# One-hots of a graph network on the vector engine: tile by tile with a key per partition, sums 38 columns wide

## The chip, the cores and the metric

The kernel runs on one core of a Trainium2 chip. The metric is the device time of one execution in microseconds. A core has a tensor engine (PE; its weight loads are listed as PEld), a vector engine (DVE), an activation engine (ACT), GpSimd (POOL) and a sync engine (SP) that issues transfers; each works through its own queue in order and waits for others by semaphores.

## The reference

A graph of 3125 nodes and 103125 edges, sorted by receiver. A message-passing network of two steps runs on it, then two rounds of a mean over neighbours (SAGE):

```python
n = _ln(_mlp(node_feat, ...)); e = _ln(_mlp(edge_feat, ...))
for s in range(2):
    ce = concatenate([e, n[senders], n[receivers]])
    e = e + _ln(_mlp(ce, edge weights of s))
    agg = segment_sum(e, receivers, num_segments=3125)
    n = n + _ln(_mlp(concatenate([n, agg]), node weights of s))
x = _layernorm(x + _mlp(n, decoder))
# then, for h = x and h = relu(conv(x)):
#   conv(h) = (segment_sum(h[src], dst) / max(deg, 1)) @ W_l + b + h @ W_r
x = _layernorm(x + conv(relu(conv(x))))
```

Features are 64 wide inside the network and 16 outside.

## The kernel before

Edges go in 101 chunks (NCH) of 1024, each of them 8 tiles (TILES) of 128 edges: an edge lies on a partition, a tile's features along the row. Pass p = 0 encodes the edges and does step 0, pass p = 1 does step 1 and also counts pairs for the SAGE rounds. Both are unrolled loops over the chunks in `edge_phase`, written out per engine; in one body an engine works on several chunks (`chunk(c, k, u, d)` gives the one d ahead).

POOL gathers the senders' rows of a chunk from a table in HBM with eight indirect DMAs (L585) into one of two slots; before the first of a chunk it waits for the indices and for `rows_in`, PE's reading of the slot's last use. PE transposes them (L1011), adds the receivers' part (L1018) and the edges' product (L1030); ACT applies SiLU (L754); PE does the second product (L987, L990); ACT squares (L759); DVE sums the squares (L1518) and takes the inverse root in 11 small dependent steps (L1344 to L1349, `inverse_sqrt`). A list of other work, `between` or `fill`, is put between these steps, one item after each. DVE then normalises (L1523), and PE can begin the next second product, which waits for that. In p = 0 the list holds `make_e1` (L1530), `receivers_one_hot` (L1507) and `sums_one_hot` (L1512); in p = 1 it holds the eight `tile` functions (L1493), and `sums_one_hot` comes after the normalising.

The sum over receivers uses that a half chunk touches at most WIN = 38 consecutive nodes. `sums_one_hot` makes for each edge a row of WCOLS = 64 floats that is 1 where the column is the receiver's number relative to the half's base (`rel_em`), for all eight tiles in one TENSOR_TENSOR against `iota`, into one of two `ohe_ring` slots. `seg` multiplies (L1051): the edges' 64 features are the weights, the one-hot of the tile is the moving operand, and `ps_seg` takes the result; in p = 0 a product with ones (L1057) counts the edges. `add_up` (L1547) adds the 38 used columns to `agg`.

In p = 1 `pair_one_hots` makes two one-hots per chunk. `lo_rows` copies the chunk's keys into `now_key` (L1482) and makes the low one, 8 tiles of 128 columns of bf16 over the low seven bits of the sender's number, in one TENSOR_TENSOR (L1484). `tile` makes the wide one tile by tile, 950 columns against `pair_iota` with a key per partition (L1493). PE multiplies the two (L971, `count_pairs`) and ACT evacuates the counts (L745).

In about half of the chunks a body also does one step of a node block (`node_step`, `node_z`, `new_x1`): small products, an inverse root and additions that go from engine to engine. On DVE they come after `sums_one_hot` of the same body. A second branch (`g` = 1) for graphs without these bounds isn't run here.

Of the kernel before, what the change touches and what calls it, by code (L numbers as in the profile page):

```python
# [12 lines left out]
P = 128  # L13
HALF = 512
CHUNK = 2 * HALF
TILES = CHUNK // P
# [4 lines left out]
WIN = 38  # L21
# [1 line left out]
RUN = 256  # L23
PROWS = PARTS * D_NODE
SROWS = D + PROWS
WCOLS = 64
SWEEP = 256
NT = -(-N_NODES // P)
NPAD = SWEEP * -(-NT * P // SWEEP)
# [43 lines left out]
def build(nc, I, out):  # L73
# [4 lines left out]
    with ctx:  # L78
        def sb(name, shape, dt=f32):
            return ctx.enter_context(nc.sbuf_tensor(name, shape, dt))  # L80
# [13 lines left out]
        def bc(ap, shape):  # L94
            return ap.to_broadcast(shape)
# [85 lines left out]
        idx_ring = [sb(f"idx_ring{u}", [P, TILES], i32) for u in range(DEPTH)]  # L181
        idxd_ring = [sb(f"idxd_ring{u}", [P, TILES], i32) for u in range(DEPTH)]
        prw_ring = [sb(f"prw_ring{u}", [WROWS, 2, D], bf16) for u in range(DEPTH)]
        now_key = [sb(f"now_key{q}", [P, TILES]) for q in range(2)]


        set_words = SPAN * PAIRS // 2
# [4 lines left out]
        def part(words, dt=f32, rows=P):  # L192
# [12 lines left out]
        ohf_ring = [part(CHUNK // 2, bf16, WROWS) for u in range(DEPTH)]  # L205
        ohe_ring = [part(TILES * WCOLS).rearrange("p (t w) -> p t w", t=TILES) for u in range(DEPTH)]
        e0_ring = [part(HALF) for u in range(DEPTH)]
# [4 lines left out]
        dst_em, rel_em, key_em = (part(NCH * TILES) for i in range(3))  # L212
        iota = part(PAIRS)
# [30 lines left out]
        pair_oh = [w.bitcast(bf16).rearrange("p (t k) -> p t k", t=GROUP)  # L244
                   for w in (words[:, 2 * HALF:2 * HALF + GROUP * PAIRS // 2], pair_words)]
        pairs_out = [words[:, (6 + q) * HALF:(6 + q) * HALF + PAIRS // 2].bitcast(bf16) for q in range(2)]
        lo_oh = [e0_ring[q].bitcast(bf16).rearrange("p (t l) -> p t l", t=TILES) for q in range(2)]
        pair_iota = h_buf[0][:, 0:PAIRS // 2].bitcast(f16)
        lo_em = dst_em
# [30 lines left out]
        sums = "idx_in0 idx_in1 gathered0 gathered1 seg added swept_oh"  # L280
        block_only = " ".join(n for n in names.split()
                              if not n.startswith(("attr", "enc", "e1_out", "blk_zt", "blk_e1")))
        counting = " e1_in0 e1_in1 src_in keyed now lo pair_oh paired halved out0 out1"
        PH = [sems(f"p{p}", (names, block_only + counting, sums, sums)[p]) for p in range(4)]
        edges_done = sem("edges_done")

# [925 lines left out]
        def _(dve):  # L1212
            v = nc.vector
# [263 lines left out]
            def pair_one_hots(c, k, u):  # L1477

                s, q = PH[1], u % 2

                def lo_rows():
                    v.tensor_copy(now_key[q][:, :], key_em[:, c * TILES:(c + 1) * TILES]).then_inc(s["now"], 1)  # L1482
                    wait(dve, s["paired"], 2 * c - 2)
                    v.tensor_tensor(lo_oh[q], bc(iota[:, 0:P].unsqueeze(1), [P, TILES, P]),  # L1484
                                    bc(lo_em[:, c * TILES:(c + 1) * TILES].unsqueeze(2), [P, TILES, P]),
                                    ALU.is_equal).then_inc(s["lo"], 1)

                def tile(t):
                    g, i = divmod(t, GROUP)
                    if i == 0:  # L1490
                        wait(dve, s["paired"], 2 * c - 1 + g)
                        dve.wait_ge(s["now"], c + 1)
                    ins = v.tensor_scalar(pair_oh[g][:, i, :], pair_iota, now_key[q][:, t:t + 1], None, ALU.is_equal)  # L1493
                    if i == GROUP - 1:
                        ins.then_inc(s["pair_oh"], 1)

                return [lo_rows] + [lambda t=t: tile(t) for t in range(TILES)]

            def edge_phase(p, g):
                s = PH[p]  # L1500
# [8 lines left out]

                def sums_one_hot(c, k, u):  # L1510

                    v.tensor_tensor(ohe_ring[u], bc(iota[:, 0:WCOLS].unsqueeze(1), [P, TILES, WCOLS]),  # L1512
                                    bc(rel_em[:, bass.ds(c * TILES, TILES)].unsqueeze(2), [P, TILES, WCOLS]),
                                    ALU.is_equal).then_inc(s["ohe"], 1)

                def variance(i, sq, done, c):
                    dve.wait_ge(sq, c + 1)
# [350 lines left out]
```

## Time and profile before

| | us |
|---|---|
| median of 3 runs | 2561.8 |
| lowest, highest | 2554.0, 2564.4 |
| the profiled run's own time | 2561.3 |
| its span | 2559.1 |

The profile is one execution. A group of instructions is given with its busy time and the mean duration of one; the duration runs from the start to the end as recorded, and the next instruction of an engine may start before that end, so what one costs an engine is read from start to start in the timeline. The chain of waits is followed back from the last instruction, at each step to what released it. "issue" is time for which no wait accounts.

### The profile page before, as it was taken

To read this page: it belongs to the slowest core of one execution; us is meant where nothing else is said; L and a number is where in the kernel's file an instruction comes from. 1 tells how busy PE (TensorE), PEld (TensorE's weight loads), DVE (VectorE), ACT (ScalarE), POOL (GpSimd) and SP (SyncE) were. 2 spreads that over 40 slices of the span, in tenths; PEclk is the share of its full clock that TensorE was granted. 3 is DMA by queue.
4 is the path that set the end of the run, shared out by engine and by line. 5 is a ranking of instruction groups with operands and counts; after the bars stand their busy time and mean duration, and the time that the engine had idled before them with its cause. 6 is when DMAs were issued, how large, how long until landed. Compare 5 with 4: busy or idle time off the path is not lost.

```text
span 2559.1 us, 46231 instructions
## 1 busy us (share of the span) xinstructions
PE 2114.1 (83%) x14169; PEld 1311.2 (51%) x14169; DVE 1689.0 (66%) x5470; ACT 636.4 (25%) x1117; POOL 1655.7 (65%) x1628
## 2 busy tenths in 40 slices
PE   8798899999898998984788878788778788777676
PEld 5465566666665665662444444444444444444436
DVE  5476566676575675664787768878778777777212
ACT  2233233333233332320222222222222122222111
POOL 1677767777777777653777767777767767764000
PEclk9999999999899999985888988889889888889756
DMA  2333233333232332322333333333333333321804
GB/s 60 83 87 79 75 82 85 80 85 88 69 93 75 84 83 75 83 59 64 93 96 93 94 82 98 88 92 95 87 93 95 81 91 96 82 64 39 336 20 172
DMA packets 217807, 228.72 MB, mean 89 GB/s; under 512 B 127661, under 2 KB 139054, under 8 KB 216130
## 3 DMA queue, kind: packets, MB, share of 16 engines
q1 hardware_dynamic: 162226, 170.94, 20.3%
q0 software_dynamic: 51712, 53.06, 11.3%
q8 instruction: 118, 1.93, 0.3%
q10 hardware_dynamic: 3616, 1.69, 0.3%
q14 instruction: 135, 1.11, 0.1%
HBM read 173.12 MB, written 52.41 MB: 88 GB/s over the span
## 4 chain that ended last, share of the span: by engine, by line
PE 39%; DVE 20%; POOL 15%; DMA 11%; issue 10%; ACT 2%; DVEq 1%; SPq 0%; ACTq 0%; POOLq 0%
POOL arena L585 15%; PE ps_y L990 8%; DMA arena<-send_tab,idx_ring 6%; DVE arena L1493 5%; DMA idx_ring<-in_src_em 4%; PE ps_pre L1030 4%; PE ps_seg L1051 3%; PE ps_zt L971 3%; PE ps_pre L1011 3%; PE ps_y L987 2%; DVE arena L1523 2%; DVE arena L1512 2%; DVE rstd_buf L1349 2%; PE ps_zt L998 2%; PE ps_pre L1018 2%
## 5 line engine op out<-in xcount | busy, mean ns | idle before, releaser
L585 POOL DMA_INDIRECT arena<-send_tab,idx_ring x1616 | 1642.6, 1016 | 686.4 <-issue 493.0
L1518 DVE TENSOR_REDUCE var_buf<-arena 128x8 f32<-128x520 f32 x303 | 209.6, 693 | 370.2 <-ACT arena L759 370.1
L754 ACT ACTIVATE arena<-ps_pre,packed 128x512 f32<-128x512 f32 x303 | 208.5, 688 | 896.1 <-PE ps_pre L1030 603.5
L1493 DVE TENSOR_SCALAR arena<-arena,now_key 128x950 bf16<-128x950 f16 x808 | 382.3, 480 | 10.4 <-PE ps_zt L971 5.3
L1051 PEld LDWEIGHTS ps_seg<-arena 128*64 128x64 f32 x4848 | 292.9, 146 | 185.0 <-issue 179.2
L990 PE MATMUL ps_y<-w_bd,arena 128*128 128x128 f32 x2424 | 387.0, 308 | 0.0
L990 PEld LDWEIGHTS ps_y<-w_bd,arena 128*128 128x128 f32 x2424 | 325.3, 209 | 77.5 <-issue 77.5
L1051 PE MATMUL ps_seg<-arena 128*64 128x64 f32 x4848 | 335.8, 236 | 0.2 <-DVE agg L1547 0.2
L759 ACT ACTIVATE arena<-ps_y 128x512 f32<-128x512 f32 x303 | 181.0, 597 | 507.7 <-PE ps_y L990 505.9
L1030 PE MATMUL ps_pre<-arena,packed 128*128 128x512 f32 x404 | 265.0, 742 | 3.2 <-ACT arena L765 3.2
L1011 PE MATMUL ps_pre<-ident,arena 128*128 128x128 f32 x808 | 144.9, 309 | 147.4 <-DMA arena<-send_tab,idx_ring 147.4
L1547 DVE TENSOR_TENSOR agg<-agg,ps_seg 128x76 f32 (+1 forms) x404 | 84.5, 209 | 184.9 <-PE ps_seg L1051 132.7
L1523 DVE TENSOR_TENSOR arena<-ps_y,rstd_buf 128x512 f32<-128x512 f32 x303 | 200.2, 688 | 7.0
L1011 PEld LDWEIGHTS ps_pre<-ident,arena 128*128 128x128 f32 x808 | 106.0, 159 | 188.9 <-issue 163.7
L971 PE MATMUL ps_zt<-arena 128*128 128x494 bf16 (+1 forms) x800 | 175.6, 372 | 0.0
L987 PE MATMUL ps_y<-b_rows,ones_bf 3*128 3x512 bf16 x303 | 125.6, 415 | 42.8 <-DVE arena L1523 32.7
L971 PE MATMUL ps_pre<-arena 128*128 128x494 bf16 x408 | 154.6, 379 | 0.0
L971 PE MATMUL ps_y<-arena 128*128 128x456 bf16 x408 | 147.6, 362 | 0.0
L1512 DVE TENSOR_TENSOR arena<-arena 128x512 f32<-128x512 f32 x202 | 138.0, 683 | 0.0
L1484 DVE TENSOR_TENSOR arena<-arena 128x1024 bf16<-128x1024 f32 x101 | 123.0, 1218 | 0.0
L971 PEld LDWEIGHTS ps_zt<-arena 128*128 128x128 bf16 x800 | 80.4, 100 | 78.1 <-issue 6.8
L1530 DVE SCALAR_TENSOR_TENSOR arena<-ps_zt,packed,arena 128x512 f32<-128x512 f32 x101 | 76.5, 757 | 65.9 <-PE ps_zt L998 64.3
(207 smaller groups left out, 2175.5 us busy)
## 6 DMA issues: line engine op xcount, KB each, us to landing
arena<-rel_dram SPq DMA_DIRECT2D x202, 228.0 KB
arena<-pairs_dram SPq DMA_DIRECT2D x9, 3087.5 KB, 15.1
arena<-send_tab,idx_ring POOLq DMA_INDIRECT x1616
e_dram<-arena SPq DMA_DIRECT2D x101, 256.0 KB
arena<-e_dram SPq DMA_DIRECT2D x101, 256.0 KB
pairs_dram<-arena SPq DMA_DIRECT2D x88, 237.5 KB
prw_ring<-recv_parts SPq DMA_DIRECT2D x404, 14.2 KB
arena<-pairs_dram SPq DMA_DIRECT2D x2, 2375.0 KB, 8.3
```

The lines of the kernel that those rows point to most:

```text
L585: nc.gpsimd.indirect_dma_start(out=ring[u][:, t, :], out_offset=None, in_=tab, in_offset=bass.IndirectOffsetOnAxis(ap=idx_ring[u][:, t:t + ...
L754: nc.scalar.activation(h_buf[i], ps_pre[i][:, :], ACT.Silu, bias=bias).then_inc(h, 1)
L759: nc.scalar.activation(sq_buf[i][:, :, 0:D], y_bank(i)[:, :].rearrange("p (t d) -> p t d", d=D), ACT.Square, scale=D ** -0.5).then_inc(sq, 1)
L971: last = mm(pair_bank(q, bk)[:, 0:hi - lo], lo_oh[q][:, t, :], pair_oh[g][:, i, lo:hi], start=t == 0, stop=t == TILES - 1)
L990: last = mm(y_bank(i)[:, j * P:(j + 1) * P], h_buf[i][:, j * P:(j + 1) * P], w1_bd[w][:, :], start=False, stop=j == J - 1)
L1011: last = mm(ps_pre[1][:, j * P:(j + 1) * P], ring[u][:, 2 * j:2 * j + 2, :].rearrange("p t d -> p (t d)"), ident[:, :], is_transpose=ring ...
L1030: mm(ps_pre[1][:, :], w_e[p][:, :], e, start=False, stop=True).then_inc(s["blk_pre"], 1)
L1051: last = mm(ps_seg[at:at + rows, 2 * hf * WCOLS:(2 * hf + 1) * WCOLS], z, ohe_ring[u][:, t, :], start=j == 0, stop=j == J - 1)
L1493: ins = v.tensor_scalar(pair_oh[g][:, i, :], pair_iota, now_key[q][:, t:t + 1], None, ALU.is_equal)
L1512: v.tensor_tensor(ohe_ring[u], bc(iota[:, 0:WCOLS].unsqueeze(1), [P, TILES, WCOLS]), bc(rel_em[:, bass.ds(c * TILES, TILES)].unsqueeze(2), ...
L1518: v.tensor_reduce(out=var_buf[:, i * TILES:(i + 1) * TILES], in_=sq_buf[i][:, :, :], axis=AX.X, op=ALU.add).then_inc(done, 1)
L1523: v.tensor_tensor(z[:, :, :], y_bank(i)[:, :].rearrange("p (t d) -> p t d", d=D), bc(rstd_buf[:, i * TILES:(i + 1) * TILES].unsqueeze(2), ...
```

## The change

`sums_one_hot` (both passes) makes the one-hot with eight TENSOR_SCALARs, one per tile, each with its column of `rel_em` as a key per partition, and WCOLS is 38 and no longer 64: each tile's one-hot, and each half's columns in `ps_seg`, are 38 wide. `lo_rows` makes the low one-hot with eight TENSOR_SCALARs against `pair_iota` (float16). The copy of the keys into `now_key`, its buffers and its semaphore are gone, and `tile` reads `key_em` at its place. The semaphores that tell of the finished one-hots are raised by the last of each eight.

```diff
-WCOLS = 64
+WCOLS = WIN
...
-        now_key = [sb(f"now_key{q}", [P, TILES]) for q in range(2)]
...
                 def lo_rows():
-                    v.tensor_copy(now_key[q][:, :], key_em[:, c * TILES:(c + 1) * TILES]).then_inc(s["now"], 1)
                     wait(dve, s["paired"], 2 * c - 2)
-                    v.tensor_tensor(lo_oh[q], bc(iota[:, 0:P].unsqueeze(1), [P, TILES, P]),
-                                    bc(lo_em[:, c * TILES:(c + 1) * TILES].unsqueeze(2), [P, TILES, P]),
-                                    ALU.is_equal).then_inc(s["lo"], 1)
+                    for t in range(TILES):
+                        last = v.tensor_scalar(lo_oh[q][:, t, :], pair_iota[:, 0:P],
+                                               lo_em[:, c * TILES + t:c * TILES + t + 1], None, ALU.is_equal)
+                    last.then_inc(s["lo"], 1)
...
                         wait(dve, s["paired"], 2 * c - 1 + g)
-                        dve.wait_ge(s["now"], c + 1)
-                    ins = v.tensor_scalar(pair_oh[g][:, i, :], pair_iota, now_key[q][:, t:t + 1], None, ALU.is_equal)
+                    ins = v.tensor_scalar(pair_oh[g][:, i, :], pair_iota,
+                                          key_em[:, c * TILES + t:c * TILES + t + 1], None, ALU.is_equal)
...
                 def sums_one_hot(c, k, u):
 
-                    v.tensor_tensor(ohe_ring[u], bc(iota[:, 0:WCOLS].unsqueeze(1), [P, TILES, WCOLS]),
-                                    bc(rel_em[:, bass.ds(c * TILES, TILES)].unsqueeze(2), [P, TILES, WCOLS]),
-                                    ALU.is_equal).then_inc(s["ohe"], 1)
+                    for t in range(TILES):
+                        last = v.tensor_scalar(ohe_ring[u][:, t, :], iota[:, 0:WCOLS],
+                                               rel_em[:, c * TILES + t:c * TILES + t + 1], None, ALU.is_equal)
+                    last.then_inc(s["ohe"], 1)
```

## Rows read from the trace of the kernel before

**Rows 1.** The page's first part: busy time, share and instructions of each engine.
```profile
PE 2114.1 (83%) x14169; PEld 1311.2 (51%) x14169; DVE 1689.0 (66%) x5470; ACT 636.4 (25%) x1117; POOL 1655.7 (65%) x1628
```

**Rows 2.** Busy time by stretch: length, then PE, PEld, DVE, ACT, POOL.
```profile
115.00:1160.00 1045.00, 955.15 (x7697) 642.26 (x7697) 677.59 (x2036) 332.49 (x521) 752.73 (x776) 0.96 0.31 80
...
1205.00:2360.00 1155.00, 923.26 (x5095) 512.25 (x5096) 885.94 (x2985) 244.10 (x428) 846.01 (x793) 0.88 0.33 87
```

**Rows 3.** The gathers' line over the trace (min/median/max ns), then as group per pass.
```profile
L585 POOL DMA_INDIRECT arena<-send_tab,idx_ring x1616: 938/944/3046, 64.9 to 2338.9; - x180
...
L585 POOL DMA_INDIRECT arena<-send_tab,idx_ring x775 | 750.6, 969 | 267.0 <-issue 228.2 <-PE ps_pre L1018 29.0 <-DMA idx_ring<-in_src_em 9.8
...
L585 POOL DMA_INDIRECT arena<-send_tab,idx_ring x792 | 844.0, 1066 | 291.6 <-issue 251.4 <-PE ps_pre L1018 38.3 <-DMA idx_ring<-in_src_em 1.8
```

**Rows 4.** Timeline of DVE and PE, p = 0: start, duration (us), engine, line, operation.
```profile
384.10 0.68 DVE L1512 TENSOR_TENSOR arena<-arena 128x512 f32<-128x512 f32 x1
384.71 0.16 DVE L1348 SCALAR_TENSOR_TENSOR newton_t<-newton_t,var_buf 128x16 f32<-128x16 f32 x1
...
387.13 0.38 PE L987 MATMUL ps_y<-b_rows,ones_bf 3*128 3x512 bf16 x1 [0.17 <-DVE arena L1523]
...
393.14 0.68 DVE L1512 TENSOR_TENSOR arena<-arena 128x512 f32<-128x512 f32 x1
```

**Rows 5.** Waits (total us, times, longest): p = 0 first, then p = 1.
```profile
PE ps_pre L1011 <- DMA arena<-send_tab,idx_ring: 34.6, 35, 2.4
...
PE ps_pre L1011 <- DMA arena<-send_tab,idx_ring: 93.0, 40, 4.1
```

**Rows 6.** Chain, shares by line: 115:1160, 1450:1545, 2205:2345, then 1205:1450, 1545:1625 us.
```profile
by line: POOL arena L585 20.5%; issue 12.9%; PE ps_y L990 12.8%; DMA arena<-send_tab,idx_ring 8.5%; DMA idx_ring<-in_src_em 4.9%; PE ps_zt L998 4.2%; PE ps_y L987 3.7%; DVE arena L1523 3.2%; DVE arena L1512 2.8%; DVE rstd_buf L1349 2.6%; PE
...
by line: DVE arena L1493 18.3%; PE ps_pre L1030 8.8%; PE ps_y L990 7.9%; PE ps_zt L971 7.8%; PE ps_seg L1051 7.6%; issue 4.9%; DVE arena L1523 4.4%; PE ps_pre L1011 4.2%; DVE arena L1512 3.2%; DVE rstd_buf L1349 2.6%; PE ps_pre L1018 2.5%; 
...
by line: DVE arena L1493 16.7%; PE ps_pre L1030 9.7%; PE ps_seg L1051 8.8%; PE ps_zt L971 8.2%; PE ps_y L990 6.2%; issue 4.9%; PE ps_pre L1011 4.6%; DVE arena L1523 4.0%; DVE arena L1512 3.4%; PE ps_pre L1018 2.9%; PE ps_pre L971 2.4%; DVE 
...
by line: POOL arena L585 27.9%; DMA arena<-send_tab,idx_ring 14.6%; issue 10.7%; DMA idx_ring<-in_src_em 9.9%; PE ps_pre L1030 5.7%; PE ps_pre L971 5.3%; PE ps_y L971 4.9%; PE ps_seg L1051 4.3%; PE ps_y L990 4.3%; ACT arena L745 3.0%; PE ps
...
by line: PE ps_zt L971 15.4%; POOL arena L585 14.7%; DMA arena<-send_tab,idx_ring 10.3%; PE ps_seg L1051 8.5%; PE ps_pre L1030 8.1%; issue 6.6%; PE ps_y L990 6.6%; DMA idx_ring<-in_src_em 5.2%; ACT arena L745 4.6%; PE ps_pre L1011 4.0%; PE 
```

**Rows 7.** Timeline of DVE: instructions with a key per partition and their followers.
```profile
22.51 0.87 DVE L1251 TENSOR_SCALAR arena<-extra,base_f 112x512 bf16<-112x512 f32 x2
23.30 0.35 DVE L1275 CAST base_i<-ps_node 1x202 int32<-1x202 f32 x1
...
67.42 0.28 DVE L1314 TENSOR_SCALAR w_ag<-packed 128x128 f32<-128x128 f32 x1
67.61 0.24 DVE L1315 TENSOR_SCALAR w_ag<-packed 64x64 f32<-64x64 f32 x1
```

**Rows 8.** Timeline of POOL and DVE, p = 1; last, L1493's group on the page.
```profile
1240.37 0.18 DVE L1482 COPY now_key<-arena 128x8 f32<-128x8 f32 x1
1240.44 1.22 DVE L1484 TENSOR_TENSOR arena<-arena 128x1024 bf16<-128x1024 f32 x1
1240.88 1.60 POOL L585 DMA_INDIRECT arena<-send_tab,idx_ring  x1 [0.30 <-DMA idx_ring<-in_src_em]
...
1247.68 0.46 DVE L1493 TENSOR_SCALAR arena<-arena,now_key 128x950 bf16<-128x950 f16 x1
1248.06 0.15 DVE L1347 TENSOR_TENSOR newton_t<-rstd_buf 128x8 f32<-128x8 f32 x1
...
L1493 DVE TENSOR_SCALAR arena<-arena,now_key 128x950 bf16<-128x950 f16 x808 | 382.3, 480 | 10.4 <-PE ps_zt L971 5.3 <-PE ps_y L971 3.8
```

**Rows 9.** Timeline of PE: weights rows*columns, then the moving operand.
```profile
313.17 1.10 PE L929 MATMUL ps_node<-packed,hn 64*128 64x64 f32 x8
...
383.71 0.97 PE L1051 MATMUL ps_seg<-arena 128*64 128x64 f32 x16
...
1490.85 1.06 PE L952 MATMUL ps_node<-packed,tabn 64*128 64x16 f32 x8
```

More of the change, by code:

```diff
@@ L282, in build @@
                               if not n.startswith(("attr", "enc", "e1_out", "blk_zt", "blk_e1")))
-        counting = " e1_in0 e1_in1 src_in keyed now lo pair_oh paired halved out0 out1"
+        counting = " e1_in0 e1_in1 src_in keyed lo pair_oh paired halved out0 out1"
         PH = [sems(f"p{p}", (names, block_only + counting, sums, sums)[p]) for p in range(4)]
```

## The prediction

> **What bounds the kernel now.** I read the busy line first: PE is busy 83% of the span, DVE 66%, POOL 65%; none is full [rows 1]. Then the busy time by stretch: the edge pass p = 0 runs from 115 to 1160 us and the pass p = 1 from 1205 to 2360 us, together 2200 of 2559.1 us, for 101 chunks each: 10.4 us and 11.5 us per chunk [rows 2]. What the change touches lies in these passes.
>
> Two loops take turns in setting the pace. One is POOL's: eight gathers per chunk at a median of 944 ns, each followed by an idle 0.30 us that no wait explains (the time of issuing the next), so at least 8 x 1.25 = 10.0 us per chunk. In p = 0 a gather takes 969 ns in the mean, in p = 1 1066 ns [rows 3]. The other is the loop PE, ACT, DVE, PE: second product, square, variance, Newton steps with other work between them, normalise, next second product. In a stretch where nothing else holds it, it needs 9.0 us (L1512 at 384.10 and again at 393.14), and PE starts the next second product after a wait of 0.17 us on L1523 [rows 4]. The waits show both: POOL waits for PE's rows_in 29.0 us in p = 0 and 38.3 us in p = 1 [rows 3], PE waits for gathers 34.6 us (35 times) and 93.0 us (40 times) [rows 5]. The two are close to a tie, which matters below.
>
> The chain of waits says how much of each pass hangs on the instruction that the change rewrites. Over p = 0 L1512 holds 2.8% of 1045 us, 29 us; at 0.60 us apiece (next paragraph) that is 49 of 101 chunks. In p = 1 it stands in five stretches of node steps, with 3.2% of 95 us in the first and 3.4% of 140 us in the last; the three between have 330 us with about 3.5%: 19 us in all, or 32 chunks. Between these stretches POOL, its gathers and their indices lead the chain, as from 1205 to 1450 us [rows 6]. L1484 is in none of these lists.
>
> **The sums' one-hots, both passes.** Removed: one TENSOR_TENSOR of 512 elements; the next DVE instruction starts 384.71 - 384.10 = 0.61 us after it [rows 4]. Added: eight TENSOR_SCALARs of 38 elements with a key per partition. No such short one stands in the trace, so I take the start-to-start times of instructions of this kind without a wait between them. L1251 (512 float elements in, key per partition) runs twice in 23.30 - 22.51 = 0.79 us, 0.395 each; L1314 (128 elements) holds the engine for 67.61 - 67.42 = 0.19 us [rows 7]. The line through both has 0.12 us fixed and 0.53 ns per element; 38 elements come to 0.14 us, eight to 1.14 us. The change is +0.54 us per chunk where 0.60 was. Bounds: the fixed part could overlap in a series, as it does for the COPY of L1482, after which the next starts in 0.07 us [rows 8]: 8 x 0.07 = 0.56, no change. Above, if short ones are no shorter than L1314: 8 x 0.19 = 1.52, +0.9 us. I take 0.14, as the two rows are the same kind and L1251 is a pair back to back.
>
> The Trainium skill (VectorE: DVE Perf Modes, on the TRN2 errata) has another price: 58 cycles plus the elements over the mode's factor, which for 38 elements in a mode of two is 77 cycles, 80 ns by that page's clock, 0.64 us for eight. By it the sum would lose nearly its whole loss; it is the second rival. L1314's 0.19 us lies above what the same formula gives for 128 elements (127 ns).
>
> **The senders' low one-hots, p = 1 only.** Removed: L1482 (0.07 us to the next start) and L1484, 1.22 us long; the next can start some 0.08 us before its end, as after L1512 (0.68 long, 0.61 to the next): 1.14. Together 1.21 us [rows 8]. Added: eight of 128 two-byte elements. L1493 (950 elements of two bytes, same kind) takes 0.38 us to the next start, so with 0.12 fixed 0.27 ns per element: 0.155 us, eight 1.24 us [rows 8]. Upper bound by L1314: 1.5 us; lower 8 x 0.07 = 0.56 us. I take +0.03 us, and as L1484 is not in the chain's lists it weighs little: it has the cover of the waits for seg and square. The dropped wait on the copied keys was met anyway. Reading the keys at their place costs nothing more.
>
> **The columns, 64 to 38.** PE does 16 products into ps_seg per half in p = 0, 0.97 us with the tail [rows 9]. Each has its own weight load, and rows tell which of the two sets the spacing: eight instructions with 128 weight columns take 1.10 us at 64 moving columns and 1.06 at 16 [rows 9]. A quarter of the columns saves 0.04 us in eight, 5 ns apiece, tail included. With 64 weight columns and 64 moving ones load and product are in the same balance, so 38 moving columns wait for the load. I take 0; lower bound, if the product set the spacing alone, 26/64 of it (third rival). The addition L1547 reads the same 76 elements.
>
> **POOL.** A gather that starts while one of the removed instructions runs is held: the gather at 1240.88 starts 0.44 us into L1484 and takes 1.60 us, not 0.94 [rows 3, 8]. A start comes every 1.25 us, so it meets L1484 in 1.14/1.25 of the chunks and waits on average half of it: 0.52 us; L1512 likewise 0.60/1.25 x 0.30 = 0.14 us. That is 0.66 of the 0.98 us per chunk by which p = 1's gathers exceed 944 ns, which fits. The new series holds a start for one short instruction at most, if others can get in between; mean 0.07 us per series (two in p = 1). Gathers in L1493's series are not held for the whole series: with 3.6 us of it per chunk, all excess of p = 1 is 0.98. So POOL's own pace gains 0.66 - 0.14 = 0.5 us per chunk in p = 1 and 0.14 - 0.07 = 0.07 in p = 0. It counts only where POOL leads: outside the five stretches of p = 1 a third to two thirds of the chain is POOL's (27.9 + 14.6 + 10.7 + 9.9% from 1205 to 1450 us, 14.7 + 10.3 + 6.6 + 5.2% from 1545 to 1625 [rows 6]), half of 590 us, some 26 chunks: -13 us; about 41 chunks in p = 0: -3 us. Ends: 0, and -50 - 7 if every chunk gained.
>
> **What of DVE's part lies on the path.** In the 81 chunks of the chain +0.54 us would be +44 us. Some of them follow a point where POOL has been held up; there the loop runs at 9.0 us against POOL's 10.0 and has 1 us to give, so 0.54 is hidden. The waits of POOL are few and short, and per stretch about three of nine chunks are such: I keep 37 and 26 chunks, 63 x 0.54 = +34 us. In chunks that POOL paces, PE's wait of about 1 us for the gather hides it (without this cover it would cost 0.54 there too). Queued behind the longer series on DVE are normalise in p = 0 (PE's second product waits for it) and, in p = 1, the node steps' zn, n_fm and x1, for which PE stands idle at the head of its queue; these are part of the 63.
>
> **Sum.** +34 (sums' one-hots) + 1 (low one-hots) - 16 (POOL) + 0 (columns) = +19, and +3 as a POOL gather holds up DVE's series in turn (L1493 has a mean of 480 ns where it takes 0.46 undisturbed [rows 8], 4% more; 0.05 us per series x 63 chunks): +22 us. The profiled run took 2561.3 us (span 2559.1), the median is 2561.8; the forecast is **2583 us**, +0.9%.
>
> **Rivals.**
> 1. Faster, by POOL alone: DVE's extra time is hidden in the tie everywhere but in a third of the 63 chunks (+11), and POOL gains in most chunks since the loop follows it (-43 of the 57). 2530 us. For it: the excess in p = 1 is large and the loop's 9.0 us is far under 11.5. Against: the chain spends 565 us of p = 1 in stretches led by DVE and PE. It decides if the extra time per chunk stays under the 1 us by which PE waits for gathers. 17%.
> 2. The short instructions overlap as the COPY does (0.08 us each): sums +0.04 x 63 = +3, low one-hots -0.5 us mostly covered, POOL -16. 2548 us. Against: L1251's pair. The rule of the Trainium skill's page on VectorE would end here too, by 80 ns apiece. 20%.
> 3. The columns do count: the chain holds PE L1051 with 7.6% and 8.8% in two node stretches of p = 1 [rows 6]; 8% of the whole pass is 92 us, and 26/64 of that -37. 2583 - 37 = 2546 us. Against: rows 9. 5%.
> 4. Slower still: all 81 chunks count and short instructions cost 0.19 (+0.9 x 81 = +73), POOL gains 10: 2624 us. Also if back-to-back short instructions keep POOL out for the whole series. 10%.
> The forecast has the other 48%, with a range of its own of 2572 to 2605 us.
>
> **Chances and range.** A measurement can tell about 0.5%, 13 us. Slower by more: forecast's 45 of 48 and rival 4, and little else: 0.55. Within: 3 of the forecast, about half of rivals 2 and 3 with some of 1: 0.22. Faster: 0.23. The range for eight in ten reaches from 2538 to 2615 us.
>
> **What would show it.** L1512's group in the new profile: eight times the count, spacing of 0.14 us (0.08 for rival 2, 0.19 for 4). L1051: same spacing per product, 0.97 us per 16 (0.7 for rival 3). Gathers in p = 1: mean about 1000 ns, down from 1066, no more of 1.6 us. PE's waits for L1523 and the node steps grow by 0.5 us where they stood; PE's waits for gathers shrink. p = 0 ends some 20 us later, p = 1 is nearly as long as before. I am wrong if p = 0 doesn't lengthen: then the extra DVE time had cover that the chain doesn't show, or wasn't there.

## The result, and the profile after

The changed kernel takes 2600.68 us (median; 2584.05 to 2609.66) where the one before took 2561.53 in the same comparison: a ratio of 1.0143, with a 95% interval of 1.0112 to 1.0175. The profiled run took 2605.37 us, its span is 2603.3 us and its mean granted clock 0.875, against 2561.3, 2559.1 and 0.891. The forecast was 2583, its range 2538 to 2615.

Some lines have moved up by one or two: the gathers are L584, the low one-hots L1483, the pair one-hots L1491, the products into ps_seg L1050; the sums' one-hots stay L1512 and the normalisation L1523. First the busy line of the page and its chain by engine, which before had POOL with 15% and DVE with 20%, and three of its groups (busy us, mean ns | idle before, and for whom).

```profile
PE 2120.6 (81%) x14169; PEld 1324.6 (51%) x14169; DVE 1819.5 (70%) x7490; ACT 635.8 (24%) x1117; POOL 1581.0 (61%) x1628
...
PE 47%; DVE 34%; issue 7%; POOL 4%; DMA 4%; ACT 2%; DVEq 1%; ACTq 0%; SPq 0%; POOLq 0%
...
L1512 DVE TENSOR_SCALAR arena<-arena 128x38 f32<-128x38 f32 x1616 | 270.3, 264 | 0.0
...
L986 PE MATMUL ps_y<-b_rows,ones_bf 3*128 3x512 bf16 x303 | 129.9, 429 | 139.1 <-DVE arena L1523 136.4
...
L1483 DVE TENSOR_SCALAR arena<-arena 128x128 bf16<-128x128 f16 x808 | 146.2, 272 | 0.0
```

Against [rows 1] DVE is busy 130 us more and POOL 75 us less, and the chain has gone from POOL to DVE and PE. The windows of the two passes, columns as in [rows 2]:

```profile
115.00:1160.00 1045.00, 928.95 (x7479) 627.43 (x7479) 714.46 (x2647) 327.10 (x512) 742.55 (x775) 0.94 0.30 79
1205.00:2360.00 1155.00, 911.08 (x4946) 509.86 (x4946) 938.61 (x4185) 238.12 (x417) 783.07 (x796) 0.85 0.34 89
```

The granted clock is lower in both, 0.94 for 0.96 and 0.85 for 0.88, and fewer products fit into the same time. The windows are the same stretches of time for both kernels, though p = 1 begins 28 us later in the changed one (first gather at 1211 us, not 1183), so its window holds the start of the pass and ends before its last gathers. The gathers, as in [rows 3]: the line over the whole trace, the group of p = 0 and that of p = 1.

```profile
L584 POOL DMA_INDIRECT arena<-send_tab,idx_ring x1616: 938/944/1685, 65.2 to 2375.5; - x180
...
L584 POOL DMA_INDIRECT arena<-send_tab,idx_ring x774 | 740.2, 956 | 300.6 <-issue 232.3 <-PE ps_pre L1017 66.7 <-DMA idx_ring<-in_src_em 1.5
...
L584 POOL DMA_INDIRECT arena<-send_tab,idx_ring x796 | 783.2, 984 | 419.1 <-issue 252.0 <-PE ps_pre L1017 96.3 <-DMA idx_ring<-in_src_em 70.8
```

A gather takes 984 ns in p = 1 for 1066, and POOL now waits for PE: 66.7 us for 29.0 in p = 0, 96.3 for 38.3 in p = 1. What [rows 5] showed the other way round, PE's waits for gathers, has shrunk, in p = 0 to a single wait of 0.5 us (total us, times, longest; p = 0, then p = 1). Of the 57.3 us in p = 1 19.7 are the first wait of the pass, which in the kernel before lies ahead of the window, so 38 us stand against the 93.0 there:

```profile
PE ps_pre L1010 <- DMA arena<-send_tab,idx_ring: 0.5, 1, 0.5
...
PE ps_pre L1010 <- DMA arena<-send_tab,idx_ring: 57.3, 20, 19.7
```

The timeline of the place of [rows 4], with products of [rows 9] that follow it:

```profile
387.48 0.80 PEld L1050 LDWEIGHTS ps_seg<-arena 128*64 128x64 f32 x16 [0.76 <-issue]
387.49 0.92 PE L1050 MATMUL ps_seg<-arena 128*64 128x38 f32 x16
387.85 1.41 DVE L1512 TENSOR_SCALAR arena<-arena 128x38 f32<-128x38 f32 x8
389.04 0.21 DVE L1347 SCALAR_TENSOR_TENSOR newton_t<-newton_t,var_buf 128x16 f32<-128x16 f32 x1
...
391.56 0.38 PE L986 MATMUL ps_y<-b_rows,ones_bf 3*128 3x512 bf16 x1 [0.95 <-DVE arena L1523]
...
397.62 1.31 DVE L1512 TENSOR_SCALAR arena<-arena 128x38 f32<-128x38 f32 x8
```

The series holds DVE for 389.04 - 387.85 = 1.19 us, where one instruction held it for 0.61. PE stands 0.95 us at the head of its queue for the normalisation, where it stood 0.17, and from one series to the next it takes 9.77 us, not 9.04. Sixteen products take 0.92 us for 0.97, and their weight loads 0.80 of it.

Last, the chain by line from 115 to 1160 us and from 1450 to 1545 us, as the first two of [rows 6]:

```profile
by line: PE ps_y L989 21.9%; issue 10.0%; DVE arena L1512 9.3%; PE ps_zt L997 7.2%; PE ps_y L986 6.6%; DVE arena L1523 5.2%; DVE rstd_buf L1348 4.2%; PE ps_pre L1010 3.6%; DVE newton_t L1346 3.5%; DVE newton_t L1347 3.4%; DVE arena L1506 3.
...
by line: DVE arena L1491 17.5%; PE ps_zt L970 9.0%; PE ps_y L989 8.4%; PE ps_pre L1029 8.1%; PE ps_seg L1050 7.8%; DVE arena L1512 5.5%; PE ps_pre L1010 3.7%; PE ps_pre L970 3.3%; PE ps_y L970 3.0%; DVE arena L1523 2.9%; issue 2.8%; PE ps_y
```

The gathers led p = 0 with 20.5%; they are gone from the head of the list, and L1512 has 9.3% of 1045 us, 97 us, or 81 chunks at 1.20 us, where it had 49.

To compare kernels I take the length of a pass from its first to its last gather in the timeline (POOL issues 808 in each). Between kernels whose code for a pass is the same, this length agreed within 9 us, so differences of that size say nothing. The lengths come from one profiled run each, the ratios from all runs; the profiled run of `low_only` took 2537.81 us, 15 more than its median, and that of `after_moved` 2599.19, 14 more. "Clock" is the granted clock from 1205 to 2360 us.

```
kernel          p=0    p=1   clock   ratio to before (95% interval)
before         1066   1156   0.88    1
after          1089   1164   0.85    1.0143 (1.0112 to 1.0175)
sums_only      1087   1192   0.84    1.0275 (1.0220 to 1.0330)
low_only       1066   1130   0.89    0.9842 (0.9792 to 0.9892)
cols_only      1051   1180   0.84    1.0060 (1.0025 to 1.0095)
after_moved    1082   1172   0.85    1.0097 (1.0059 to 1.0134)
series64       1104   1141   0.87    1.0100 (1.0073 to 1.0128)
const_key      1058   1143   0.87    0.9929 (0.9894 to 0.9963)
series_p0      1090   1178   0.84    1.0162 (1.0116 to 1.0207)
series_p1      1058   1195   0.85    1.0098 (1.0067 to 1.0128)
products38     1065   1182   0.85    1.0110 (1.0073 to 1.0147)
low_quarters   1065   1151   0.88    0.9959 (0.9939 to 0.9980)
no_copy        1060   1155   0.89    0.9983 (0.9963 to 1.0002)
low_moved      1054   1121   0.89    0.9809 (0.9779 to 0.9839)
```

### The profile page after: what moved, and what is told of

Read it like the earlier page. It is cut to its first block, busy times and chain, and to the rows that moved or that the text cites. A ratio compares the mean times of both kernels' runs of the same rounds, so it can differ in the third digit from the quotient of the medians.

```text
span 2603.3 us, 48051 instructions
## 1 busy us (share of the span) xinstructions
PE 2120.6 (81%) x14169; PEld 1324.6 (51%) x14169; DVE 1819.5 (70%) x7490; ACT 635.8 (24%) x1117; POOL 1581.0 (61%) x1628
## 4 chain that ended last, share of the span: by engine, by line
PE 47%; DVE 34%; issue 7%; POOL 4%; DMA 4%; ACT 2%; DVEq 1%; ACTq 0%; SPq 0%; POOLq 0%
PE ps_y L989 13%; DVE arena L1491 8%; DVE arena L1512 6%; POOL arena L584 4%; DVE arena L1523 4%; PE ps_y L986 4%; PE ps_zt L970 3%; PE ps_seg L1050 3%; PE ps_pre L1029 3%; PE ps_zt L997 3%; PE ps_pre L1010 3%; DVE rstd_buf L1348 3%; DVE newton_t L1347 2%; DVE newton_t L1346 2%; DVE arena L1506 2%
## 5 line engine op out<-in xcount | busy, mean ns | idle before, releaser
L584 POOL DMA_INDIRECT arena<-send_tab,idx_ring x1616 | 1568.0, 970 | 797.6 <-issue 496.8
L989 PE MATMUL ps_y<-w_bd,arena 128*128 128x128 f32 x2424 | 410.4, 321 | 0.0
L1491 DVE TENSOR_SCALAR arena<-arena 128x950 bf16<-128x950 f16 x808 | 382.6, 480 | 19.5 <-PE ps_zt L970 12.0
L989 PEld LDWEIGHTS ps_y<-w_bd,arena 128*128 128x128 f32 x2424 | 346.2, 220 | 81.4 <-issue 81.4
L1050 PEld LDWEIGHTS ps_seg<-arena 128*64 128x64 f32 x4848 | 280.7, 144 | 174.3 <-issue 169.5
L1050 PE MATMUL ps_seg<-arena 128*64 128x38 f32 x4848 | 316.4, 236 | 0.2 <-DVE agg L1547 0.2
L1512 DVE TENSOR_SCALAR arena<-arena 128x38 f32<-128x38 f32 x1616 | 270.3, 264 | 0.0
L1523 DVE TENSOR_TENSOR arena<-ps_y,rstd_buf 128x512 f32<-128x512 f32 x303 | 200.0, 687 | 7.0
L970 PE MATMUL ps_zt<-arena 128*128 128x494 bf16 (+1 forms) x800 | 191.0, 396 | 0.0
L986 PEld LDWEIGHTS ps_y<-b_rows,ones_bf 3*128 3x128 bf16 x303 | 28.0, 92 | 241.0 <-DVE arena L1523 209.2
L1483 DVE TENSOR_SCALAR arena<-arena 128x128 bf16<-128x128 f16 x808 | 146.2, 272 | 0.0
```

What stands on the lines that cost most here:

```text
L584: nc.gpsimd.indirect_dma_start(out=ring[u][:, t, :], out_offset=None, in_=tab, in_offset=bass.IndirectOffsetOnAxis(ap=idx_ring[u][:, t:t + ...
L970: last = mm(pair_bank(q, bk)[:, 0:hi - lo], lo_oh[q][:, t, :], pair_oh[g][:, i, lo:hi], start=t == 0, stop=t == TILES - 1)
L986: mm(y_bank(i)[:, :], ones_bf[0:PARTS, :], b1_rows[w][:, :, :].rearrange("a t d -> a (t d)"), start=True, stop=False)
L989: last = mm(y_bank(i)[:, j * P:(j + 1) * P], h_buf[i][:, j * P:(j + 1) * P], w1_bd[w][:, :], start=False, stop=j == J - 1)
L1050: last = mm(ps_seg[at:at + rows, 2 * hf * WCOLS:(2 * hf + 1) * WCOLS], z, ohe_ring[u][:, t, :], start=j == 0, stop=j == J - 1)
L1491: ins = v.tensor_scalar(pair_oh[g][:, i, :], pair_iota, key_em[:, c * TILES + t:c * TILES + t + 1], None, ALU.is_equal)
```

## The experiments

**The parts, one by one.** `sums_only` is the kernel before with the sums' series and 38 columns:

```diff
-WCOLS = 64
+WCOLS = WIN
...
-                    v.tensor_tensor(ohe_ring[u], ...
+                    for t in range(TILES):
+                        last = v.tensor_scalar(ohe_ring[u][:, t, :], iota[:, 0:WCOLS],
+                                               rel_em[:, c * TILES + t:c * TILES + t + 1], None, ALU.is_equal)
```

> The sums' one-hots alone as eight TENSOR_SCALARs of 38 columns; the low one-hots stay one TENSOR_TENSOR with their copied keys. Theory (DVE's extra 0.6 us per chunk lies in the loop from one second product to the next; POOL's gain comes mostly from the low one-hots' long instruction, which is kept here): a larger loss than the whole change, +45 to +50 us, ratio about 1.018; gathers in p = 1 stay near 1040 ns. Rival (the loss comes from the low one-hots' series or from reading the keys at their place): at most half of the loss, +0 to +20 us.

Measured 2629.39 us, 68 us more than before, where the theory had 45 to 50. The part costs more alone than the whole change does, and the loss is in both passes, +21 us in p = 0 and +36 in p = 1. `low_only` is the other part: the whole change with the tensor-tensor of the sums and WCOLS = 64 put back.

```diff
-WCOLS = WIN
+WCOLS = 64
...
-                    for t in range(TILES):
-                        last = v.tensor_scalar(ohe_ring[u][:, t, :], ...
+                    v.tensor_tensor(ohe_ring[u], ...
```

> The low one-hots alone tile by tile, keys read at their place; sums unchanged, 64 columns. Theory: DVE's time per chunk is nearly the same (1.30 us for 1.21), while the gathers in p = 1 are no longer held for up to 1.1 us, their mean falls from 1066 to about 1000 ns: -5 to -20 us, ratio 0.993 to 0.998. Rival (the series costs more than it gives): +5 us or more. Rival (POOL's gain passes through in all chunks of p = 1): -40 us.

Measured 2522.78 us: 39 us faster than before, which is the number of the second rival (POOL's gain passes through in all chunks) and twice the theory's. In the profiled run, the slowest of four, p = 0 is unchanged and p = 1 26 us shorter; the rest of the 39 us is not placed. PE's waits for gathers fell by as much (93.0 to 67.8 us, from 1205 to 2360). The change is thus a sum of two larger effects of opposite sign. `cols_only` has only WCOLS = WIN, so both the tensor-tensor and the products are narrower:

> The sums' one-hots stay one TENSOR_TENSOR, now of 8 x 38 = 304 elements instead of 512, and the products into the sums have 38 columns. Theory: the instruction takes 0.38 us to the next start, not 0.60, -0.22 us per chunk of DVE in the loop, products unchanged at 58 ns: -12 us, ratio 0.994 to 0.997. Rival (the columns count on PE): 26/64 of the products' time as well, -40 us or more, spacing of the products 35 ns.

Measured 2576.13 us, slower, though nothing in it takes longer by itself: VectorE's instruction holds it for 0.385 us in place of 0.60. p = 0 got 15 us shorter and p = 1 24 us longer, at a granted clock of 0.84. No step of the forecast had this, and later runs go after it. In `after_moved` the sums' series of p = 0 is issued behind the first normalisation instead of ahead of it:

```diff
-                    if now and not g:
-                        fill.append(lambda: sums_one_hot(*now))
...
                         normalise(1, s["blk_z"], z_blk[now[2]])
+                        if not g:
+                            sums_one_hot(*now)
```

> The whole change, but in p = 0 the sums' series stands after the normalising and no longer between the Newton steps, as it already does in p = 1. Theory (the loop from L1523 to PE's second product and back through DVE paces p = 0 where POOL doesn't, and behind the normalising DVE waits for ACT's squares anyway): p = 0 loses its whole extra time of some 25 us and a little more, since the old 0.6 us leaves the loop too: 2560 to 2575 us, ratio 1.000 to 1.006. Rival (DVE's total time counts, not its place): no change against the whole change, 1.014.

Measured 2585.53 us: 0.5% less than the whole change, of its 1.4%, with intervals that overlap. p = 0 is 7 us shorter, not 23, which is within the 9 us. The theory that p = 0 would lose its whole extra time is out. Why is open: the series may now stand ahead of other work that is waited for, and the granted clock from 115 to 1160 us is 0.92 there, for 0.94 in the whole change; no run parts the two.

**Where the sums' series costs.** `series_p0` and `series_p1` are `cols_only` with the series in one pass:

```diff
+                    if p == 0:        # series_p1: p == 1
+                        for t in range(TILES):
+                            last = v.tensor_scalar(ohe_ring[u][:, t, :], ...
+                        last.then_inc(s["ohe"], 1)
+                        return
                     v.tensor_tensor(ohe_ring[u], ...
```

> The kernel before with 38 columns, and the sums' series in pass 0 alone; pass 1 keeps one tensor-tensor per chunk, the low one-hots stay one instruction in both. Columns alone gave 2576 and the series in both passes 2629, so the two passes share 53 us. Theory A (the loss is one of DVE's time in each pass, by the chunks of it that the chain of waits goes through): pass 0, whose DVE is idle a third of the time, has the larger part only because of the place of the series ahead of the one-hots that TensorE waits for: 30 us here, 2606, and 23 in the other. Theory B (the loss is mostly in pass 1, where DVE is busiest and POOL's starts wait): 10 to 15 us here, 2588.

> The kernel before with 38 columns, and the sums' series in pass 1 alone. Theory A: 23 us over the columns alone, 2599. Theory B: 40 us over them, 2616.

Measured 2614.5 and 2594.89 us, 38 and 19 us over `cols_only`; their sum is 57, for the 53 of `sums_only`. The lengths agree: p = 0 +39, p = 1 +15. By the ratios, each against the kernel before in its own comparison, it is 1.0% and 0.4% (26 and 10 us), for 2.1% (55 us). Theory A, a loss in each pass with the larger part in p = 0, holds and theory B is out; the size in each pass is known to 10 us or so.

**What an instruction of the series costs.** In `const_key` only the operand differs:

```diff
-                        rel_em[:, c * TILES + t:c * TILES + t + 1]
+                        float(t)
```

> The whole change, but each of the eight series instructions of the sums compares with a constant (the tile's number) in place of the key of each partition, so the sums of the windows are not the reference's; nothing else differs, and the number and shape of the instructions are those of the whole change. Theory A (the per-partition key is the fixed part of each instruction: 0.150 us from start to start where an instruction with constants of this size would take about 0.075): 8 x 0.075 = 0.6 us less per chunk, the loss against one tensor-tensor of 0.61 us is gone, and the time falls by 45 to 75 us to 2525 to 2555. Theory B (it is the count of instructions, whatever their key is): spacing 0.15 us as before and 2600 within 8.

Measured 2548.11 us, 2.1% less than the whole change and 0.7% less than the kernel before. The sums that this kernel makes are not the reference's. The group on the page, beside that of after above:

```profile
L1512 DVE TENSOR_SCALAR arena<-arena 128x38 f32<-128x38 f32 x1616 | 178.2, 208 | 0.0
```

In the timeline the starts of one series are 0.089 us apart, in the changed kernel 0.150. The key of each partition is 0.06 us of each instruction, 0.49 us per chunk, 49 us per pass. p = 0 is 31 us shorter than in the whole change and p = 1 21 us, but in p = 1 the granted clock rose too, from 0.85 to 0.87, so the 21 are not the instruction's alone. That a series with a constant would by itself beat one tensor-tensor is not shown: eight such instructions take 0.71 us for its 0.60. Against the kernel before p = 0, where the low one-hots play no part, is 8 us shorter, within the 9 us, and in p = 1 `low_only` is shorter by 13.

**The columns.** `series64` is the whole change with WCOLS = 64:

> The whole change with the sums' columns left at 64: eight series instructions of 64 columns, products of 64 columns. Its place is between the whole change (2600.7) and what the columns do. Theory A (38 columns are free or a gain, and the length of a series instruction counts): eight instructions of 26 more float columns at the 0.53 ns per element of the prediction are 0.11 us per chunk more, over 123 chunks 14 us: about 2614. Theory B (narrower products leave TensorE with a lower granted clock in pass 1, as 0.84 against 0.88 showed where the columns alone were narrowed): the clock of pass 1 comes back and gives more than the 14 us take: 2590 or less.

Measured 2597.33 us. Both theories are half right: p = 0 is 15 us longer than in the whole change, p = 1 is 23 us shorter. The starts of the series' instructions are 0.163 us apart, 0.013 more for 26 columns, 0.5 ns each; over 101 chunks of eight that is 10.5 us, so the 15 us hold more than the series' own time, or the scatter of such lengths. Together with `cols_only` (-15 and +24 against before) the columns have now shown the same two effects twice. `products38` parts them: VectorE's instruction stays at 64 columns, only the products read and write 38.

```diff
-                                last = mm(ps_seg[at:at + rows, 2 * hf * WCOLS:(2 * hf + 1) * WCOLS], z,
-                                          ohe_ring[u][:, t, :], start=j == 0, stop=j == J - 1)
+                                last = mm(ps_seg[at:at + rows, 2 * hf * WCOLS:2 * hf * WCOLS + WIN], z,
+                                          ohe_ring[u][:, t, 0:WIN], start=j == 0, stop=j == J - 1)
```

> The kernel before with VectorE's instructions left as they are (one tensor-tensor of 8 x 64 columns per chunk) and only TensorE's products of the sums narrowed: 38 of the 64 columns are multiplied. Both halves of the columns' edit together gave 2576, with pass 0 14 us shorter and pass 1 24 us longer at a granted clock of 0.84 in place of 0.88. Theory A (it is the narrower product that leaves TensorE with the lower clock in pass 1, and the shorter compare that shortens pass 0): pass 1 about 1180 us at 0.84, pass 0 as before, total 2580 to 2590. Theory B (the narrower product is free, and pass 1 grew for another reason, such as when VectorE's shorter compare lets its next work start): 2562 within 6, clock 0.88.

Measured 2591.67 us, theory A: p = 0 as before, p = 1 26 us longer. The narrower products alone do it, and the shorter compare is what shortens p = 0. The windows of p = 1, and of a stretch of 50 us in it where the two kernels differ far more than in the mean of the pass, for this kernel (columns as above):

```profile
1205.00:2360.00 1155.00, 938.45 (x4969) 522.80 (x4970) 859.51 (x2914) 238.07 (x417) 838.34 (x789) 0.85 0.35 87
...
1430.00:1480.00 50.00, 42.32 (x200) 24.45 (x200) 30.65 (x100) 9.04 (x16) 38.72 (x38) 0.73 0.35 82
```

and the same stretch of the kernel before:

```profile
1430.00:1480.00 50.00, 36.76 (x207) 20.06 (x204) 36.72 (x120) 10.57 (x19) 39.25 (x36) 0.90 0.32 86
```

With fewer products (200 for 207) PE is busy for longer (42.32 us for 36.76), at 0.73 in place of 0.90: more of the stretch is spent at 1.2 GHz, the lower of the clock's two levels. Where the time goes shows in products that neither kernel changed. The four groups of L971 in `products38`, 1205 to 2360 us (busy, mean ns):

```profile
L971 PE MATMUL ps_zt<-arena 128*128 128x494 bf16 x387 | 156.8, 405 | 0.0
L971 PE MATMUL ps_pre<-arena 128*128 128x494 bf16 x392 | 156.1, 398 | 0.0
L971 PE MATMUL ps_y<-arena 128*128 128x456 bf16 x392 | 147.6, 377 | 0.0
L971 PE MATMUL ps_zt<-arena 128*128 128x456 bf16 x386 | 147.2, 381 | 0.0
```

and before:

```profile
L971 PE MATMUL ps_zt<-arena 128*128 128x494 bf16 x400 | 152.7, 382 | 0.0
L971 PE MATMUL ps_pre<-arena 128*128 128x494 bf16 x400 | 151.6, 379 | 0.0
L971 PE MATMUL ps_zt<-arena 128*128 128x456 bf16 x400 | 145.3, 363 | 0.0
L971 PE MATMUL ps_y<-arena 128*128 128x456 bf16 x400 | 144.7, 362 | 0.0
```

They are 23, 19, 15 and 18 ns longer. With four of each per chunk and 101 chunks that is 404 x 75 ns = 30 us, the size of the loss. That narrower products lengthen p = 1 is shown. That it goes by the granted clock fits the rows; no run set the clock by other means, and why it is granted less stays open.

**Why the low one-hots' series gains.** Three causes were possible: shorter instructions, one tensor input instead of two, or the copy that went with them. `low_quarters` cuts the tensor-tensor of the kernel before into four:

```diff
+                    for t in range(0, TILES, 2):
+                        last = v.tensor_tensor(lo_oh[q][:, t:t + 2, :], bc(iota[:, 0:P].unsqueeze(1), [P, 2, P]),
+                                               bc(lo_em[:, c * TILES + t:c * TILES + t + 2].unsqueeze(2), [P, 2, P]),
+                                               ALU.is_equal)
```

> The kernel before with the low one-hots of a chunk made by four tensor-tensor instructions of 128x256 in place of one of 128x1024, the copy and all else left. The same reads and the same elements, about 0.3 us each from start to start, some 0.05 us more in all per chunk. Theory A (the series of the low one-hots gains because POOL's gathers start between short instructions and no longer wait for the rest of a 1.2 us one): the long gathers of 1.6 us go, the wait is 0.3 us at most, and the time falls by half to three quarters of the 39 us that the series of eight gave: 2532 to 2542. Theory B (a gather waits as long as tensor-tensor instructions with two inputs of the shared memory follow each other, however they are cut, and the series gains because its instructions have one such input): 2562 within 6.

Measured 2555.2 us, 0.4% less than before, where the series of eight gave 1.6%. The time alone decides little, because the four instructions take 0.335 us each from start to start, 1.34 us together, where the one took 1.14: 0.2 us more of DVE per chunk, not the 0.05 expected. What happens to a gather is seen in the timeline of `low_quarters`, at two such places:

```profile
1219.44 1.42 DVE L1485 TENSOR_TENSOR arena<-arena 128x256 bf16<-128x256 f32 x4
1219.88 1.13 POOL L585 DMA_INDIRECT arena<-send_tab,idx_ring  x1 [0.30 <-issue]
...
1259.00 1.42 DVE L1485 TENSOR_TENSOR arena<-arena 128x256 bf16<-128x256 f32 x4
1259.69 1.56 POOL L585 DMA_INDIRECT arena<-send_tab,idx_ring  x1 [0.30 <-issue]
```

The first gather begins 0.44 us into the run of four, in the second instruction, and takes 1.13 us, 0.19 more than an undisturbed one: it was held for about the rest of that instruction and got in with two more to come. The second begins 0.69 us into the run, in the third instruction, and takes 1.56 us: it was held through the fourth as well. Of the 88 gathers that begin in such a run, the 29 of the second sort take 1.52 us in the mean and the other 59 1.16; the 87 that begin under L1484 before take 1.50. So cutting the instruction does let most gathers in, as theory A has it, and theory B's hold for as long as such instructions follow each other is seen only for those that begin in the third.

In the changed kernel, first with a series of eight under way, then under an instruction of L1491:

```profile
1302.68 1.59 DVE L1483 TENSOR_SCALAR arena<-arena 128x128 bf16<-128x128 f16 x8
1303.31 0.94 POOL L584 DMA_INDIRECT arena<-send_tab,idx_ring  x1 [0.30 <-issue]
...
1233.66 0.46 DVE L1491 TENSOR_SCALAR arena<-arena 128x950 bf16<-128x950 f16 x1
1233.75 1.19 POOL L584 DMA_INDIRECT arena<-send_tab,idx_ring  x1 [0.30 <-issue]
```

The gather in the series is not held at all, and the 93 that begin in this series take 0.944 us in the mean, 0.965 at most. But L1491 is the same kind of instruction (one tensor input and a key per partition), only 950 columns long, and it does hold them: the 142 gathers that begin under it take 1.08 us in the mean. The held gathers end a fixed time after a VectorE instruction: 1242.48 after 1241.66 in [rows 8], 1261.25 after 1260.42 and 1234.94 after 1234.12 here, about 0.82 us each (under L1491 nearly half of them 0.57). From this I estimate that a hold hardly shows when no more than 0.12 us of an instruction is left, and one of the series is 0.163 us from start to start. Between L1483 and L1491 it is the shortness of the instructions, then, that frees POOL; how much their kind adds against a tensor-tensor no run tells, as none has tensor-tensors this short. Of the 808 gathers of p = 1, 61 took over 1.5 us before, 30 in `low_quarters`, one in `low_only`. By the Trainium skill (SBUF — State Buffer, Who interferes with whom) a VectorE instruction with two SBUF inputs contends with a GpSimd instruction that reads SBUF, and a `tensor_scalar` can contend in the modes that use the port pair shared with GpSimd. The traces agree, with gathers of 1.50 us under L1484 and of 1.08 us under L1491 against 0.94; in which mode L1491 ran no row says.

`no_copy` removes only the copy and its wait:

```diff
-                    v.tensor_copy(now_key[q][:, :], key_em[:, c * TILES:(c + 1) * TILES]).then_inc(s["now"], 1)
...
-                        dve.wait_ge(s["now"], c + 1)
```

> The kernel before without the copy of a chunk's keys and the wait for it: the pair one-hots read the keys where they are, as in the whole change, and the low one-hots stay one tensor-tensor. Theory A (the copy is worth its own 0.07 us from start to start, in pass 1 alone, and its wait nothing): 101 x 0.07 = 7 us at most, 4 by the share of chunks where VectorE is late: 2558, pass 1 shorter by 4. Theory B (a good part of the 39 us that the change of the low one-hots gave is the copy's and its wait's): 2545 or less.

Measured 2558.33 us, which is theory A's number, though with the interval at 0.9963 to 1.0002 it can't be told from nothing. Theory B, 2545 or less, is out: the gain of the low one-hots isn't the copy's.

**The best version.** `low_moved` is `low_only` with the move of `after_moved`:

> The fastest kernel so far (only the low one-hots changed, 64 columns, the sums' one-hots by one tensor-tensor, 2522.8), and in pass 0 that tensor-tensor is issued behind the normalisation of the chunk instead of ahead of it. In the whole change the same move took pass 0 from 1089 to 1082 us and the total by 0.46% for a series of 1.2 us. Theory A (the place costs by its length, half as long here): 2517 within 4. Theory B (with 0.61 us there is slack enough in pass 0, since this pass was as long with the low one-hots changed as before): 2523 within 4.

Measured 2515.53 us, in theory A's range: 1.9% less than the kernel before and the lowest median here. Its interval (0.9779 to 0.9839) overlaps that of `low_only` (0.9792 to 0.9892), so that the move itself gains is not shown. p = 0 is 12 us and p = 1 9 us shorter than in `low_only`; the second isn't from the edit, which leaves p = 1 alone, and it is what sets the 9 us within which such lengths agree.

## Why the prediction was right in its range and wrong in several of its steps

Forecast were +22 us, measured by the medians +39. The way and the range came out; term by term:

**The sums' one-hots, "I take 0.14": right.** The starts are 0.150 us apart at 38 columns and 0.163 at 64, so 0.131 fixed and 0.5 ns per element, for 0.12 and 0.53. The series costs +0.59 us per chunk for the forecast +0.54. The +3 us for gathers that hold up the series wasn't there: the starts stay 0.150 us apart, and only 66 of 1414 such steps were over 0.155. The Trainium skill (VectorE: DVE Perf Modes, on the TRN2 errata) gave 80 ns; the series with a constant comes to 89, the one with a key per partition to 150. The second rival, which needed 80, is out.

**"I keep 37 and 26 chunks": at the low end in p = 0, too many in p = 1.** Without the columns' part the series costs +38 us in p = 0 and +11 in p = 1 (`series64` less `low_only`, 0.69 us more per chunk): 55 and 16 chunks' worth. Against `cols_only`, where a series costs 0.82 us more, `series_p0` and `series_p1` give 39 and 15 us, or 48 and 18 chunks. The whole change against before has +23 us in p = 0 for 0.59 us, the "some 20" foretold and 39 chunks' worth. With 9 us of scatter, 15 chunks, the 37 is possible but low; the 26 is too many. The cover is where it was named, PE's wait for gathers in p = 1. In p = 0 it ran out: those waits are down to 0.5 us. Once the loop was 0.73 us longer the chain had L1512 in 81 chunks, not 49, so a count from the chain of before is too low for an addition of this size.

**The low one-hots, "+0.03 us": near in the instruction, 0.163 us for 0.155, so 1.30 us where 1.21 was, +0.1 us per chunk.** The **POOL** step was the one mis-sized: -13 us in p = 1, measured -26 (`low_only` to before) or -28 (the whole change to `sums_only`) in the lengths, and -39 by the median of `low_only`. The hold and its end were as described, the mean gather 984 ns for the forecast 1000. What failed is the count, half of the 590 us outside the five stretches, "some 26 chunks": at 0.5 us each, 26 us are 52 chunks, and 590 us are 51 of 11.5 us. So the gain counted in all of that time, not in the share of it that the chain gives to POOL. It did lie there: of PE's 93.0 us of waits for gathers only 1.6 were in the first of those stretches (1450 to 1545 us) and none in the last, before the change.

**The columns, "I take 0": wrong.** The row read was right (0.92 us for 16, the weight loads set the pace), and rival 3 with its gain is out. But the bound was drawn on the side of a gain alone. The narrower products cost 24 to 26 us in p = 1. Nothing in the trace of before shows it, though the clock of 0.88 there showed that p = 1 spends part of its time at the lower level, and a bound from that row was to be had.

**The sum.** In p = 1: +11 (series) - 26 (low one-hots, POOL) + 23 (columns) = +8 us, where +14 + 1 - 13 stood, +2. In p = 0: +38 - 15 = +23, where the steps gave about +19. Two wrong terms of p = 1, a gain 13 too small and a loss of 23 left out, mostly cancelled, which is luck. Of the 44 us between the profiled runs that leaves 13. Five are between the passes: 57 us from the last gather of the one to the first of the next for 53, and 56 or 57 in every kernel with the keyed series ahead of the normalisation in p = 0, 50 to 53 in all others; the series in that place goes with it, a term that the sum lacked, though its 0.59 us is only a part of the five and the rest stays open. Eight are behind the last gather, where the kernels here have 220 to 231 us without order, the one before 220.

**Rivals.** The first, faster by POOL alone, asked for cover in two thirds of the chunks and is out in p = 0, though `low_only` shows that its gain was there to be had with the other part left undone. The fourth took the whole loss of 81 chunks; it is out by the size of the instruction, and its other ground, a POOL kept out for a whole series, by the gathers that begin in one of L1483 (0.944 us in the mean).

## What to carry to other kernels

Give each half of a two-part change its own forecast and its own run: here one half was worth -1.6% and the other +2.8%, and the whole hid both. Replace a wide compare of two tensor inputs by a series with scalar keys where its length is nearly matched (128 columns here) and gathers issued by POOL run beside it, since short instructions hold a gather little, and not for rows of 38, where the fixed 0.13 us per instruction is most of the cost. Before narrowing a product whose weight load sets its pace, look at the granted clock of the stretch: there was nothing to win, and the clock could be lost.

## What was not expected of the hardware

- A key per partition costs a VectorE instruction of 38 columns 0.061 us: 0.150 from start to start with it, 0.089 with a constant in its place.
- Gathers that VectorE held ended about 0.82 us after the end of one of its instructions. In a run of four tensor-tensors most got in after the one under way (1.13 us), those that began in the third only after the fourth (1.56 us); in a series of eight with 0.163 us each they took 0.94 us.
- Products of 38 columns in place of 64, with all else the same, went with a granted clock of 0.85 for 0.88 in p = 1, a pass 26 us longer, and unchanged products of the same pass 4 to 6% longer.
